# Second projection item of an attention step behind the weighted sums, its copies at the head of ACT's next step

## What was changed

On PE, `turn_sums` of the matrix before comes right after `turn_s`, ahead of the first item. The second item (queries, first keys, second values) goes from ahead of `scores` to the end of the step, behind `weighted`. On ACT, the copies that empty the half bank of that second item go from the end of the same step to the head of the next, between `copy_sums` and `exponentials`. No operation is added or removed.

```diff
@@ PE, one step
                             turn_s(g, b)
 
+                            if b:
+                                turn_sums(g, b - 1)
+                            elif earlier:
+                                turn_sums(g - 1, GB - 1)
+
                             if earlier and b == 0:
                                 project(g - 1, 0)
...
                             if b == 7:
                                 turn_o(g, 0)
 
-                            if b:
-                                turn_sums(g, b - 1)
-                            elif earlier:
-                                turn_sums(g - 1, GB - 1)
+                            if b + AHEAD < GB or more:
+                                scores(...)
+                            elif b + 2 < GB:
+                                content_alone(...)
+                            weighted(g, s, b)
 
                             if more and b == 1:
                                 queries(g + 1, 0)
...
                             if more and b == 6:
                                 values(g + 1, 1)
-
-                            if b + AHEAD < GB or more:
-                                scores(...)
-                            elif b + 2 < GB:
-                                content_alone(...)
-                            weighted(g, s, b)
@@ ACT, one step
                                 copy_sums(g - 1, GB - 1)
+                            if more and b == 2:
+                                copy_q(g + 1, 1 - s, 0)
+                            if more and b == 4:
+                                copy_q(g + 1, 1 - s, 1)
+                            if more and b == 5:
+                                copy_k(g + 1, 1 - s, 0)
+                            if more and b == 7:
+                                copy_v(g + 1, 1 - s, 1)
                             exponentials(g, b)
...
-                            if more and b == 1:
-                                copy_q(g + 1, 1 - s, 0)
-                            if more and b == 3:
-                                copy_q(g + 1, 1 - s, 1)
-                            if more and b == 4:
-                                copy_k(g + 1, 1 - s, 0)
-                            if more and b == 6:
-                                copy_v(g + 1, 1 - s, 1)
                             if b + AHEAD < GB or more:
                                 copy_f(*later(g, s, b + AHEAD))
```

More of the change, by code:

```diff
@@ L957, in round_ @@
                                 turn_o(g, 0)
-                            if b:
-                                turn_sums(g, b - 1)
-                            elif earlier:
-                                turn_sums(g - 1, GB - 1)
+                            if b + AHEAD < GB or more:
+                                scores(later(g, s, b + 2), later(g, s, b + AHEAD), g * (2 * PAIR * GB) + (2 * PAIR * (b + 1) + AT_START))
+                            elif b + 2 < GB:
+                                content_alone(later(g, s, b + 2), g * (2 * PAIR * GB) + (2 * PAIR * (GB - AHEAD) + PAIR * (b + 1 - (GB - AHEAD)) + AT_START))
+                            weighted(g, s, b)
                             if more and b == 1:
@@ L971, in round_ @@
                                 values(g + 1, 1)
-                            if b + AHEAD < GB or more:
-                                scores(later(g, s, b + 2), later(g, s, b + AHEAD), g * (2 * PAIR * GB) + (2 * PAIR * (b + 1) + AT_START))
-                            elif b + 2 < GB:
-                                content_alone(later(g, s, b + 2), g * (2 * PAIR * GB) + (2 * PAIR * (GB - AHEAD) + PAIR * (b + 1 - (GB - AHEAD)) + AT_START))
-                            weighted(g, s, b)
                     rounds(pe, round_)
```

## The program it belongs to

```python
h = tok(x, y)                                        # [128, 128, 128]
x = layer_norm(layernorm(h), ln1_g, ln1_b)
xn = layer_norm(x, ln2_g, ln2_b)
q, k, v = split(xn @ W_qkv.T)
p = pos_emb @ W_pos.T
scores = (einsum(q + u, k) + rel_shift(einsum(q + w, p))) / sqrt(16)
h = h + einsum(softmax(scores), v) @ W_out.T + b_out
h = h + ffn(layernorm(h))
```

## The kernel as it stood

| quantity | value |
|---|---|
| time, median of 3 runs | 1566.34 us (1564.68 to 1567.33) |
| time of the profiled execution | 1563.03 us |
| span of the profile | 1561.1 us |
| PE busy | 1126.5 us, 72% |
| DVE busy | 1083.5 us, 69% |
| ACT busy | 760.9 us, 49% |
| POOL busy | 471.8 us, 30% |
| mean granted TensorE clock | 0.885 of full speed |

### Profiler output for the unedited kernel

The page is one execution under the profiler, slowest core; times in us unless marked ns, Lnnn a source line. Parts: engine busy times, 40 slices in busy tenths (PEclk is TensorE's granted clock), DMA queues, the critical chain, the costliest instruction groups (busy, mean ns, idle before and its releaser), DMA issues. The chain is left out here.

```text
span 1561.1 us, 23511 instructions
## 1 busy us (share of the span) xinstructions
PE 1126.5 (72%) x7917; PEld 649.1 (42%) x7917; DVE 1083.5 (69%) x2678; ACT 760.9 (49%) x1122; POOL 471.8 (30%) x304
## 2 busy tenths in 40 slices
PE   6775776500004888888888887878888599999998
PEld 2332333200001455555555555555556444444443
DVE  4888888899975487777777777777767255555552
ACT  5432233200003577667667766776775344444444
POOL 0000000000003355665556656655554111111110
PEclk9987888755555699999999999999999899999999
DMA  4112111034420777877778878777788423333331
GB/s 123 32 68 95 54 54 55 0 132 188 165 96 27 216 215 225 239 221 226 209 223 235 235 217 235 224 224 209 215 232 244 152 69 111 110 109 109 108 110 58
DMA packets 211080, 236.78 MB, mean 152 GB/s; under 512 B 13005, under 2 KB 194765, under 8 KB 209485
## 3 DMA queue, kind: packets, MB, share of 16 engines
q1 hardware_dynamic: 211021, 236.02, 49.2%
HBM read 126.36 MB, written 105.43 MB: 148 GB/s over the span
## 5 line engine op out<-in xcount | busy, mean ns | idle before, releaser
L744 POOL TENSOR_TENSOR S<-S,mx 128x1024 f32<-128x1024 f32 x128 | 242.7, 1896 | 311.0 <-DVE mx L1154 310.8
L1150 DVE TENSOR_TENSOR S<-bank,BD 128x1024 f32<-128x1024 f32 x128 | 156.6, 1224 | 137.8 <-PE bank L850 135.8
L850 PE MATMUL bank<-KTm,QU 32*128 32x256 f32 x1024 | 184.2, 433 | 21.0 <-PE bank L850 20.6
L850 PE MATMUL bank<-Pm,QV 32*128 32x256 f32 x1024 | 187.3, 439 | 2.9 <-DVE S L1150 1.3
L1027 ACT ACTIVATE FS<-bank 128x1024 f32<-128x1024 f32 x128 | 146.3, 1143 | 65.0 <-PE bank L850 63.7
L1154 DVE TENSOR_REDUCE mx<-S 128x8 f32<-128x1024 f32 x128 | 156.2, 1220 | 4.4
L1033 ACT ACTIVATE PT<-bank 128x1024 f32<-128x1024 f32 x128 | 131.1, 1024 | 47.9 <-PE bank L902 37.7
L902 PE MATMUL bank<-ident,S 128*128 128x128 f32 x1024 | 150.1, 293 | 5.0 <-POOL S L744 5.0
L1504 ACT ACTIVATE HG<-bank,c 128x512 f32<-128x512 f32 x128 | 87.9, 687 | 105.8 <-PE bank L1400 102.5
L719 POOL MEMSET mhalf<- 128x8 f32 x1 | 0.1, 105 | 456.6 <-POOLq L176 456.6
L786 PE MATMUL bank<-ident,trig 128*128 128x128 f32 x1 | 0.4, 447 | 184.7 <-ACT trig L1038 184.7
(11 more groups left out here) (185 smaller groups left out, 2293.3 us busy)
## 6 DMA issues: line engine op xcount, KB each, us to landing
f_dram<-FS SPq DMA_DIRECT2D x128, 516.0 KB, 4.2
BD<-f_dram SPq DMA_DIRECT2D x128, 512.0 KB, 5.1
kk_dram<-KK SPq DMA_DIRECT2D x6, 2056.0 KB, 6.3
KK<-kk_dram SPq DMA_DIRECT2D x6, 2056.0 KB, 9.2
h_dram<-late SPq DMA_DIRECT2D x16, 512.0 KB, 3.6
Hx<-h_dram SPq DMA_DIRECT2D x16, 512.0 KB, 6.1
Hr<-h_dram SPq DMA_DIRECT2D x16, 512.0 KB, 6.5
h_dram<-Hr SPq DMA_DIRECT2D x16, 512.0 KB, 6.3
```

The lines of the kernel that those rows point to most:

```text
L744: pool.tensor_tensor(S[b % 4][:, :, :], S[b % 4][:, :, :], mx[:, b % 4, :].unsqueeze(2).to_broadcast([128, HEADS, N]), ALU.subtract).then_ ...
L850: return pe.matmul(bank[:, 2 * r * N:2 * (r + 1) * N], left[rows, :], right[rows, :, :], start=True, stop=True)
L1150: v.tensor_tensor(S[b % 4][:, :, :].rearrange("p (a z) k -> p a z k", z=2), psum[1][:, :].rearrange("p (a z k) -> p a z k", a=HEADS // 2, ...
```

## A guess before measuring

PE was taken to set the pace in the attention; waits of 3.6 and 1.7 us a round, 5.3 in all, could go, but the DVE and POOL chain leaves 3.7, so 15 x 3.7 = 55 us off 1566: 1511 us, range 1495 to 1540.

## On the chip

New time over old: 0.963, so faster.

The changed kernel takes 1507.34 us (median of 4 runs, 1506.76 to 1510.65) against 1565.51 us before: 58.2 us less, ratio 0.963 (95% interval 0.961 to 0.965). That lies 4 us from the 1511 us forecast. The profiled execution took 1507.80 us, its span 1505.8 us.

A forecast was written before the change was run, and what follows sets the result against it.

The forecast's parts named there:

- The waits ahead of second items go, 3.6 us a round: Attention: moved second items find the half bank empty, so nearly all of PE's 46.9 us idle in 13 rounds goes.
- Of the wait for DVE's division 1.7 us a round can go: Weighted sums after steps with second items: moved items give DVE about 1.05 us; about 1.7 of 2.8 us could go.
- The chain through DVE and POOL (scores added, maxima, centring, powers, scaling) keeps part of it: Step 1 scores to step 6 turn: little slack, 22.5 us of chain against about 20.2 of PE's work after.
- Rounds of 40.5 to 41 us, 55 us off: Attention rounds: from 44.6 us, 3.7 us less each; 15 rounds with second items give 55 us off 1566.
- PE sets the pace: Attention: PE bounds the kernel but stops for others, idling 46.9 us ahead of second items and 36.2 us for division.
- The early sums will wait 0.8 us in step 3: Step 3: the early turning of the sums will wait some 0.8 us for ACT.
- The strongest way to slower: Four steps: query copies and early sums make PE wait 1 us each, DVE chain unchanged; near 1580 us; slower 0.05.

## Review

### Why the prediction was right

**Main cause.** In the kernel before, second projection items stood on PE right behind first ones that used the same half bank, and in front of scores that DVE and ACT were waiting for. PE idled 46.9 us ahead of them in 13 rounds and 36.2 us ahead of the weighted sums. Behind the weighted sums the items find the bank empty, and they fill the time that DVE needs for its statistics. The first wait went to zero and the second to 17.9 us, the round from 44.3 to 40.2 us, the kernel from 1565.5 to 1507.3 us. Moving the items with their copies, without the earlier turning of the sums, gave 1510.7 us; the earlier turning alone gave 1566.3 us. So the items' move is the cause, and the earlier turning is worth a few us at most. At full clock the round went from 43.8 to 40.2 us. The other 0.5 us a round, some 7 us in all by that estimate, came from the clock, which fell to half behind PE's waits before and stayed up after. The head of ACT's next step is a necessary part: with the copies left at the end of the step the kernel took 1571.8 us.

**The waits ahead of second items go, 3.6 us a round.** Right as read in the trace: all of it went. But it is not what these waits were worth one by one. With the queries of step 3 left in their old place, their wait of 0.87 us came back and the kernel took 1505.9 us, the same. Waits for ACT's copies that the new order brought (16.1 us in 13 rounds) also took part of it back.

**Of the wait for DVE's division 1.7 us a round can go.** It fell by 18.3 us in 13 rounds, 1.4 us a round. As forecast, the wait of step 2 vanished (1.34 to 0) and that of step 7 halved (1.59 to 0.7 us). That step 4 would get a wait of its own, 0.72 us, was in the idea of the chain but not in this term.

**The chain through DVE and POOL (scores added, maxima, centring, powers, scaling) keeps part of it.** Right, and so is its size. The prediction counted 22.5 us of chain from the scores of step 1 to the turning of step 6. In the changed kernel that stretch took 22.5 us (858.12 to 880.58 us), against 22.9 us in the round before that was counted. It is why the round came out at 40.2 us, and not at the 39 us that both savings would have left. With POOL's powers ahead of the centring of step 3 the stretch took 21.5 us and the changed kernel 1491.8 us, 15.6 us less.

**Rounds of 40.5 to 41 us, 55 us off.** The sum started from 44.6 us, which is the 580 us window divided by 13; the rounds lay 44.3 us apart. At full clock 3.6 us a round went (43.8 to 40.2 us), as forecast (3.7). That the kernel gained 58 us and not some 15 x 3.6 = 54 is the clock, so the last few us of agreement are luck.

**PE sets the pace.** This was the loose step, though it did not spoil the sum. In steps 3 and 4 of the kernel before, the chain was level with PE: with PE at half clock for about 3 us the two steps took 12.89 us, at full clock 12.80 us, the keys waiting 0.66 us for DVE in the one and 1.44 us in the other. The same move of the powers, alone in the kernel before, shortened a full-clock round by 0.8 us, though the kernel gained only 2.2 us by it (1562.6 us) because the clock fell more often and at a higher price. In steps 7 and 0 PE did set the pace, and the same fall of the clock cost 1.5 us. The prediction saw neither the level chain nor the clock's part. The Trainium skill (TensorE: Matmul & The Clock Gate, Terms) prices throttled time at that time multiplied by one minus the granted share. By that rule 3.4 us at half clock in steps 7 and 0 (granted mean 0.85 over 11.28 us) would be an estimated 1.7 us, and 1.55 us was measured. For the fall in step 3 the rule gives an estimate of 1.8 us (3.5 us at half clock, granted mean 0.96 over 44.15 us), and such rounds took 0.2 to 0.4 us longer. The measurement decides: here the rule came out only where nothing else was level with PE.

**The early sums will wait 0.8 us in step 3.** They wait 0.4 us (5.3 us in 13 rounds), in the stretch where PE's waits were free.

**The strongest way to slower**, copies ahead of the exponentials that hold PE up, did not come: PE waits 0.26 us in steps 2 and 4 for those copies. The same danger is real on the other side of the list, as the 1571.8 us with the copies at the end of the step show.

### What to carry to other kernels

When two items share a buffer, place the second where the buffer is already empty and another engine is the slow one; it then fills a wait instead of making one. Move the consumer's instruction with it: on an engine that runs in program order, a copy left at its old place made everything behind it wait, and the whole gain was gone. Before you add up idle times, look for a second chain of the same length. If stretches with more idle time or a slower clock take no longer than others, the wait read there is free, and the next gain lies in the other chain. Judge that step by step, and at equal clock. Here one part of the diff, tried alone, took the same total as before, but only because a loss of 0.6 us a round and a clock that no longer fell cancelled.

### What the runs showed of the hardware

A wait of 1.34 us of TensorE was followed by about 3 us at a granted clock of 0.50 (1.2 GHz) in 7 of 13 rounds, and a wait of 1.59 us in three more places; the two rounds in which neither happened were granted 1.00. In the changed kernel, whose longest such wait was 0.7 us, 520 us in a row were granted 1.00. But the length of the wait alone does not decide it. With only the early sums in the kernel before, waits of up to 1.4 us stood in every round and the clock stayed at 1.00; with the early sums undone in the changed kernel it fell twice behind 0.72 us. The Trainium skill (TensorE: Matmul & The Clock Gate, Part 1) says that the gate follows how busy the engine has been; the falls all stand behind waits, which agrees. What a fall cost depended on where it came: 0.2 to 0.4 us where the chain through DVE and POOL was level with TensorE, 1.5 us where it was not.
